# The last layer norm's inverse root computed on ScalarE and VectorE, and the last store issued as two DMAs, in an eight-core post-norm transformer block

## The chip, the cores and the metric

One Trainium2 chip, eight cores, the same program on each. The time is device microseconds of the slowest core, the median of several executions. A core has five engines with queues of their own: TensorE (PE), VectorE (DVE), ScalarE (ACT), GpSimd (POOL) and SyncE (SP), which only starts DMAs. They meet through semaphores alone: one engine's instruction increments, another's waits for a count.

## What is computed

A block of attention and a mixture of experts, each followed by a layer norm that is taken over the sum with its input:

```
def _layernorm(x, axis=-1, eps=1e-05):
    m = jnp.mean(x, axis=axis, keepdims=True)
    v = jnp.var(x, axis=axis, keepdims=True)
    return (x - m) / jnp.sqrt(v + eps)
...
    x = _layernorm(x + _L0_attn_ref(x, L0_attn_w_qkv, L0_attn_w_out), axis=-1)
    x = _layernorm(x + _L0_ffn_ref(x, L0_ffn_router_w, L0_ffn_w13, L0_ffn_w2), axis=-1)
```

The input has 4 x 1024 tokens of 128 numbers in float32. Attention has 16 heads of 8. The second half routes each token to 2 of 8 experts (silu of a gate times an up projection, 256 wide, and a down projection).

## The kernel before

Each core owns 512 tokens (half a sequence), as two groups of 256, and each group is two blocks of 128 tokens, one token to a partition. Attention comes first, for both groups, with TensorE, VectorE (row maxima) and ScalarE (exponentials) all busy. Then 16 expert steps run, eight for each group: TensorE makes gate and up, ScalarE the silu, VectorE two products, TensorE the down projection into psO. The order on every engine is written out by hand, as one list of instructions for each engine; what ties the lists together is semaphores.

A layer norm of a group is spread over the engines. VectorE's `statistics` (L911) takes bn_stats of each block, `moments` (L917) makes mean and variance of them in the tile moment, and `add_eps` (L923) adds epsilon to the two variances in place and increments var_ready. GpSimd's `root` (L422) raises the sum to the power -0.5 into var and increments root_ready. VectorE's `inverse_root` (L930, L931, L932) then does one Newton step on it, three operations on 128x2, and `norm1` or `norm2` (L1054) subtracts the mean and multiplies by the root, one instruction for each block. `link` and `settle` make VectorE wait for its own former instruction through the semaphore dve_step. There are four such norms: 0 and 1 after attention, 2 and 3 after the experts, for the two groups.

The end of the program is norm 3. ScalarE's `copy_y(1)` (L840) brings the sum of the first seven experts of group 1 out of PSUM, TensorE's `last_down` (L607, L610) adds the last expert and turns the result so that tokens lie on partitions, and then come `statistics2(1)`, `root(3)`, `inverse_root(3)` and `norm2(1)`, one after the other. When `norm2(g)` has done both blocks it increments out_ready, and SyncE stores the group's 128 KB in one DMA (L388), two in all, and waits for both (out_stored). A barrier of all engines closes the program (L164).

ScalarE reads its functions from a table that has to be loaded when the function changes set (ACT_TABLE_LOAD, placed by the compiler ahead of the first function of another set). The tile unread is written by activations whose only use is to have a table loaded early.

Of the kernel before, what the change touches and what calls it, by code (L numbers as in the profile page):

```python
# [27 lines left out]
P = 128  # L28
# [132 lines left out]
def post_ln_block(nc, head_rows, xT, xres, w_qkv, w_out, router_t, w13, w2, out):  # L161
    share_scratch = nc.dram_tensor("share_scratch", (GROUPS, NX * GT, P), F32).ap()

    with ExitStack() as ctx:  # L164
        def sb(name, shape, dt=F32):
            return ctx.enter_context(nc.sbuf_tensor(name, shape, dt))
# [4 lines left out]
        def sem(name):  # L171
            return ctx.enter_context(nc.semaphore(name))
# [37 lines left out]
        stats = sb("stats", [P, NORMS, 6])  # L210
        moment = sb("moment", [P, NORMS, 2])
        var = sb("var", [P, 2, NORMS])
        x1_sb = sb("x1_sb", [P, GT, E])
        x1T_sb = sb("x1T_sb", [P, G])
        x1T_hi = sb("x1T_hi", [P, GROUPS, G], F32R)
# [62 lines left out]
        h_done = sem("h_done")  # L278
        y_ready, y_copied, y_turned = sem("y_ready"), sem("y_copied"), sem("y_turned")
        out_ready, out_stored = sem("out_ready"), sem("out_stored")  # L280


        FIRST = [(QX[:, 0, :], psO[:, :], 0, 0), (KX[:, 0, 0:BANK], psM[:, :], 1, 0), (KX[:, 0, BANK:S], wide[1][:, 0:BANK], 1, 1)]
# [38 lines left out]
        @block.sync  # L322
        def _(sp):
            sp.dma_start(xT_sb[:, 0:BANK], xT[:, 0:BANK]).then_inc(x_in[0], 16)
            sp.wait_ge(qk_in, 16)
            sp.wait_ge(x_in[0], 16)
            sp.dma_start(xT_sb[:, BANK:S], xT[:, BANK:S]).then_inc(x_in[1], 16)
            sp.dma_start(w_v_sb[:, :], w_qkv[:, 2 * E:3 * E]).then_inc(v_in, 16)

            def load_expert(e):  # L330
                sp.dma_start(w13_in[:, e % WBUF, :], w13[e]).then_inc(experts_in[e], 16)
                sp.dma_start(w2_sb[:, e, :, :], w2[e].rearrange("(k p) h -> p k h", p=P)).then_inc(experts_in[e], 16)

            for e in range(2):
                load_expert(e)

            def load_shift(pg):

                g, pair = divmod(pg, PAIRS)
                slot, at = slot_of(pair)  # L340
                sp.wait_ge(shift_copied, pg + 1)
                row = slot * SLOT + TERMS
                first = QX[row:row + 1, at:at + 1, g * G:(g + 1) * G].bitcast(F32)
                sp.dma_start(bass.AP(first.tensor, first.offset, [[SLOT * DEPTH * OWN, 2], [P, GT], [1, P]]),
                             shift_sb[:, :].bitcast(F32)).then_inc(shift_in, 16)

            def spread_shares(g):

                sp.wait_ge(shares_copied, g + 1)
                sp.dma_start(share_scratch[g], shares_sb[:, :]).then_inc(shares_stored, 16)  # L350
                sp.wait_ge(shares_stored, (g + 1) * 16)
                for piece, (first, last) in enumerate(((0, FIRST_SHARES), (FIRST_SHARES, NX))):
                    row = share_scratch[g:g + 1, first * GT:last * GT, :].rearrange("o r p -> o (r p)")
                    sp.dma_start(share_in[:, g, first:last, :].rearrange("p e t -> p (e t)"),
                                 row.to_broadcast([P, (last - first) * G])).then_inc(shares_in[g][piece], 16)

            sp.wait_ge(kx_cleared, 1)
            sp.wait_ge(q_cleared, 1)
            for t in Q_TERMS:
                lay_q(sp, 0, t)  # L360
            for pg in range(PGS):
                load_shift(pg)
                if pg == 0:
                    for t in K_TERMS:
                        if K_PART[t] == 1:
                            lay_k(sp, 0, t)
                    for t in Q_TERMS:
                        lay_q(sp, 1, t)
                if pg == 1:
                    for t in K_TERMS:  # L370
                        lay_k(sp, 1, t)
                if pg == 2:
                    for e in range(2, WBUF):
                        load_expert(e)
                if pg == 4:
                    sp.dma_start(wout_sb[:, :], w_out).then_inc(weights_in, 16)
                    sp.dma_start(router_sb[:, :], router_t).then_inc(weights_in, 16)
                    sp.dma_start(xres_sb[:, :, :, :], xres.rearrange("p (g t h) -> p g t h", g=GROUPS, t=GT)).then_inc(xres_in, 16)
                if 3 <= pg < 3 + NX - WBUF:
                    e = WBUF + pg - 3  # L380

                    sp.wait_ge(w_split, e - WBUF + 1)
                    load_expert(e)
            for g in range(GROUPS):
                spread_shares(g)
            for g in range(GROUPS):
                sp.wait_ge(out_ready, g + 1)
                sp.dma_start(out[:, g * GT * E:(g + 1) * GT * E].rearrange("p (t h) -> p t h", t=GT),  # L388
                             out_sb[:, g, :, :]).then_inc(out_stored, 16)
            sp.wait_ge(out_stored, GROUPS * 16)  # L390

        @block.gpsimd
        def _(pool):

            nc.gpsimd.memset(ident[:, :], 0.0).then_inc(ident_step, 1)
            pool.wait_ge(ident_step, 1)
            nc.gpsimd.affine_select(out=ident[:, :], in_=ident[:, :], compare_op=ALU.not_equal, fill=1.0, base=0,
                                    pattern=[[-1, P]], channel_multiplier=1).then_inc(ident_ready, 1)
            nc.gpsimd.memset(KX[:, 1:DEPTH, :].rearrange("p a t -> p (a t)").bitcast(F32), -1.0).then_inc(kx_cleared, 1)
            nc.gpsimd.memset(VX[:, :, :, :], 0.0).then_inc(ident_step, 1)  # L400
            pool.wait_ge(ident_step, 2)
            nc.gpsimd.memset(VX[:, :, :, D:D + 1], 1.0).then_inc(vx_ready, 1)
            nc.gpsimd.memset(minus_half[:, :], -0.5)
            for e in range(NX):
                nc.gpsimd.memset(expert[:, e:e + 1], float(e))
            nc.gpsimd.memset(shares[:, :, :], 0.0).then_inc(constants_ready, 1)

            def low_part(i):

                pool.wait_ge(part_high, i + 1)  # L410
                pool.wait_ge(late_read, i + 1)
                nc.gpsimd.tensor_tensor(parts_of(i, 1), late_x[:, i, :], parts_of(i, 0).bitcast(F32), ALU.subtract).then_inc(part_low, 1)

            def low_weights(e):
                pool.wait_ge(w_high, e + 1)
                nc.gpsimd.tensor_tensor(w13_lo[:, e, :], w13_in[:, e % WBUF, :], w13_hi[:, e, :].bitcast(F32), ALU.subtract).then_inc(w_split, 1)  # L416

            def root(n):

                pool.wait_ge(var_ready, n + 1)  # L420
                blocks = slice(n * GT, (n + 1) * GT)
                nc.gpsimd.tensor_tensor(var[:, 0, blocks], moment[:, blocks, 1], minus_half[:, blocks], ALU.pow).then_inc(root_ready, 1)  # L422

            def low_tokens(g):
                pool.wait_ge(x1T_high, g + 1)
                nc.gpsimd.tensor_tensor(x1T_lo[:, g, :], x1T_sb[:, :], x1T_hi[:, g, :].bitcast(F32), ALU.subtract).then_inc(x1T_split, 1)

            for i in range(LATE_PARTS):
                low_part(i)
            for e in range(NX):  # L430
                low_weights(e)
            root(0)
            low_tokens(0)
            root(1)
            low_tokens(1)
            root(2)
            root(3)

        @block.tensor
        def _(pe):  # L440
# [285 lines left out]
        def _(act):  # L726
# [115 lines left out]
            for f in range(STEPS):  # L842
                silu(f)
                if f == 1:
                    copy_attT(1)
                if f == 5:
                    copy_x1T(1)
                if f == NX - 1:
                    copy_shares(1)
                if f == 6:  # L850
                    router_exps(1)
                if f == NX + 3:
                    copy_y(0)
            copy_y(1)

        @block.vector
        def _(dve):
# [67 lines left out]
            def inverse_root(n):  # L925
# [3 lines left out]
                inverse, factor = (var[:, m, blocks] for m in range(2))  # L929
                link(nc.vector.tensor_tensor(factor, inverse, inverse, ALU.mult))  # L930
                link(nc.vector.scalar_tensor_tensor(out=factor, in0=factor, scalar=-0.5, in1=moment[:, blocks, 1], op0=ALU.mult, op1=ALU.mult))  # L931
                link(nc.vector.scalar_tensor_tensor(out=inverse, in0=factor, scalar=1.5, in1=inverse, op0=ALU.add, op1=ALU.mult))  # L932

            def residual(g):
# [115 lines left out]
            def norm2(g):  # L1050
                dve.wait_ge(y_turned, (g + 1) * GT)
                for t in range(GT):
                    n = (GROUPS + g) * GT + t
                    last = nc.vector.tensor_scalar(out_sb[:, g, t, :], y_turned_in[g][t], moment[:, n, 0:1], var[:, 0, n:n + 1],  # L1054
                                                   ALU.subtract, ALU.mult)
                last.then_inc(out_ready, 1)

            def statistics2(g):
                for t in range(GT):
                    dve.wait_ge(y_turned, g * GT + (t + 1 if g else GT))  # L1060
                    statistics(GROUPS + g, y_turned_in[g][t], t)
                moments(GROUPS + g)
                add_eps(GROUPS + g)

            normalize(QUADS - 1)
            for f in range(STEPS):
# [22 lines left out]
            inverse_root(2)  # L1089
            norm2(0)  # L1090
            statistics2(1)
            inverse_root(3)
            norm2(1)


# [44 lines left out]
```

## Time and profile before

| | us |
|---|---|
| median of 3 runs | 155.9 (155.84 to 155.91) |
| the profiled execution | 155.63 |
| its span on the slowest core (first to last instruction) | 153.8 |
| spans of the eight cores | 152.9 to 153.8 |
| PE busy | 141.0 (92% of the span) |
| DVE busy | 119.9 (78%) |
| ACT busy | 99.3 (65%) |
| POOL busy | 25.7 (17%) |

The span is counted from the first to the last instruction of a core; 1.83 us of the profiled execution's time lie outside it. Busy shares are means over the whole span and say little of its last 6 us, where PE falls to nothing and the other engines work one after the other. The granted clock of TensorE was 0.993 to 1.000 on all cores.

### The profile page before, as it was taken

Reading aid. Unit: us, or ns where it says so; the run is one execution under the profiler, and the core shown is the slowest. Engines: PE = TensorE matmul, PEld = TensorE weight load, DVE = VectorE, ACT = ScalarE, POOL = GpSimd, SP = SyncE. Lnnn points to the kernel's source line nnn. Section 1 sums busy time; section 2 is a strip of 40 time slices with the busy share of each in tenths; the row PEclk is TensorE's granted clock in tenths of the full one; section 3 lists DMA queues with packets and bytes.
Section 4 is the critical chain, followed back from the end, with each engine's and each line's share of the span. In section 5 each row is a group of like instructions: output and inputs, shape, how many; then the busy total and the mean of one; then the engine's idle time right before and its main releaser. Section 6 shows DMA issues by size and latency. Waiting matters only on the chain.

```text
span 153.8 us, 4277 instructions; the slowest of 8 cores (152.9 to 153.8 us)
## 1 busy us (share of the span) xinstructions
PE 141.0 (92%) x1776; PEld 98.2 (64%) x1776; DVE 119.9 (78%) x215; ACT 99.3 (65%) x149; POOL 25.7 (17%) x36
## 2 busy tenths in 40 slices
PE   0798979999999999999999999999999999999960
PEld 0332556555665665655656665677899999999950
DVE  4059989898998989989999999845189895466763
ACT  3345458998998898897888787879732672323100
POOL 7913600320330330230000001010001100001000
PEclk9999999999999999999999999999999999999999
DMA  3571356373173300000000000000090004500011
GB/s 101 110 182 34 77 145 138 86 195 105 31 162 107 103 7 0 5 1 4 1 5 1 4 1 7 0 5 0 6 253 19 6 0 52 223 4 0 0 34 34
DMA packets 6290, 8.64 MB, mean 56 GB/s; under 512 B 992, under 2 KB 3776, under 8 KB 6272
## 3 DMA queue, kind: packets, MB, share of 16 engines
q1 hardware_dynamic: 5888, 7.99, 20.2%
q10 hardware_dynamic: 384, 0.40, 1.1%
q8 instruction: 14, 0.23, 0.6%
q14 instruction: 4, 0.03, 0.1%
HBM read 6.30 MB, written 0.28 MB: 43 GB/s over the span
## 4 chain that ended last, share of the span: by engine, by line
PE 70%; issue 11%; ACT 7%; DVE 4%; DMA 4%; POOL 1%; POOLq 0%; DVEq 0%; ACTq 0%
PE psO L515 19%; PE wide L499 11%; PE wide L480 10%; ACT probs L767 5%; PE psO L655 5%; PE wide L614 5%; PE wide L616 4%; PE wide L615 4%; DMA w_qk_sb<-w_qkv 2%; PE psM L556 2%; DMA KX<-k_parts 2%; DVE maxima L875 2%; PE psM L550 1%; PE psO L445 1%; PE wide L445 1%
## 5 line engine op out<-in xcount | busy, mean ns | idle before, releaser
L875 DVE TENSOR_REDUCE maxima<-wide 128x2 f32<-128x1024 f32 x64 | 77.5, 1222 | 5.7 <-PE wide L480 4.6
L767 ACT ACTIVATE probs<-wide 128x1024 f32<-128x1024 f32 x64 | 65.1, 1023 | 10.5 <-PE wide L499 8.7
L515 PE MATMUL psO<-probs,VX 128*32 128x128 f32 x1024 | 40.4, 278 | 0.0
L480 PE MATMUL wide<-KX,QX 32*128 32x512 f32 x128 | 31.8, 495 | 2.2 <-DMA KX<-k_parts 0.9
L515 PEld LDWEIGHTS psO<-probs,VX 128*32 128x32 f32 x1024 | 24.3, 109 | 13.0 <-issue 11.4
L499 PE MATMUL wide<-QX,KX 32*128 32x256 f32 x256 | 31.0, 325 | 0.0
L499 PEld LDWEIGHTS wide<-QX,KX 32*128 32x128 f32 x256 | 18.7, 183 | 10.3 <-issue 8.6
L835 ACT ACTIVATE silu_sb<-wide 128x512 f32<-128x512 f32 x16 | 9.6, 599 | 17.2 <-PE wide L616 17.1
L614 PE MATMUL wide<-x1T_hi,w_hi 128*128 128x256 f32 x64 | 20.6, 322 | 0.0
L480 PEld LDWEIGHTS wide<-KX,QX 32*128 32x128 f32 x128 | 11.9, 183 | 10.0 <-DVE KX L865 3.0
L616 PE MATMUL wide<-x1T_hi,w_lo 128*128 128x256 f32 x64 | 18.1, 283 | 0.0
L615 PE MATMUL wide<-x1T_lo,w_hi 128*128 128x256 f32 x64 | 18.1, 282 | 0.0
L416 POOL TENSOR_TENSOR w_lo<-w_in,w_hi 128x512 fp32r<-128x512 f32 x8 | 10.2, 1273 | 39.7 <-ACT w_hi L761 39.7
L1038 DVE TENSOR_TENSOR silu_sb<-wide,silu_sb 128x512 f32<-128x512 f32 x16 | 10.9, 689 | 7.5 <-PE wide L616 7.5
L655 PE MATMUL psO<-hT,w_sb 128*128 128x256 f32 x60 | 14.9, 378 | 0.0
L422 POOL TENSOR_TENSOR var<-moment,minus_half 128x2 f32<-128x2 f32 x4 | 2.8, 696 | 65.2 <-DVE moment L923 65.2
L614 PEld LDWEIGHTS wide<-x1T_hi,w_hi 128*128 128x128 f32 x64 | 12.2, 191 | 0.9 <-issue 0.6
L615 PEld LDWEIGHTS wide<-x1T_lo,w_hi 128*128 128x128 f32 x64 | 12.2, 191 | 0.2
L616 PEld LDWEIGHTS wide<-x1T_hi,w_lo 128*128 128x128 f32 x64 | 12.2, 190 | 0.0
L655 PEld LDWEIGHTS psO<-hT,w_sb 128*128 128x128 f32 x60 | 10.5, 190 | 1.0
L1047 DVE TENSOR_TENSOR hT<-silu_sb,share_in 128x512 f32<-128x512 f32 x16 | 11.1, 704 | 0.0
L445 PE MATMUL psO<-xT_sb,w_rows_sb 128*128 128x512 f32 x2 | 2.1, 1140 | 4.8 <-ACT w_rows_sb L735 4.8
(118 smaller groups left out, 108.9 us busy)
## 6 DMA issues: line engine op xcount, KB each, us to landing
w_in<-w SPq DMA_DIRECT2D x8, 256.0 KB, 3.4
share_in<-share_scratch SPq DMA_DIRECT2D x2, 768.0 KB, 5.8
w_sb<-w SPq DMA_DIRECT2D x8, 128.0 KB, 3.6
KX<-k_parts SPq DMA_DIRECT2D x3, 256.0 KB, 4.4
xT_sb<-xT SPq DMA_DIRECT2D x2, 256.0 KB, 3.5
share_in<-share_scratch SPq DMA_DIRECT2D x2, 256.0 KB, 4.3
QX<-q_parts SPq DMA_DIRECT2D x3, 128.0 KB, 2.4
KX<-k_parts ACTq DMA_DIRECT2D x2, 128.0 KB, 2.6
```

The costliest lines, as they stand in the source:

```text
L416: nc.gpsimd.tensor_tensor(w13_lo[:, e, :], w13_in[:, e % WBUF, :], w13_hi[:, e, :].bitcast(F32), ALU.subtract).then_inc(w_split, 1)
L480: last = nc.tensor.matmul(target[:, head * BANK:(head + 1) * BANK], QX[rows, at, token:token + P], KX[rows, at, half * BANK:(half + 1) * B ...
L499: last = nc.tensor.matmul(target[:, head * BANK + k * G:head * BANK + (k + 1) * G], KX[rows, at, keys], QX[rows, at, g * G:(g + 1) * G], s ...
L515: last = nc.tensor.matmul(psO[at:at + VCOLS, pg % 2 * P:(pg % 2 + 1) * P], VX[:, j * KT + k, 2 * pair + head, :], probs[:, n % PBUF, head ...
L614: nc.tensor.matmul(target, high, high_t, start=True, stop=False)
L615: nc.tensor.matmul(target, high, low_t, start=False, stop=False)
L616: return nc.tensor.matmul(target, low, high_t, start=False, stop=True)
L655: last = nc.tensor.matmul(y_bank, w2_sb[:, e, blk, :], hT[:, f % HBUF, blk, :], start=False, stop=(f in (NX - 1, STEPS - 2) and blk == BLO ...
L767: nc.scalar.activation(probs[:, n % PBUF].rearrange("p h t -> p (h t)"), wide[buffer_of("scores", n)][:, :], ACT.Exp, scale=SCALE).then_in ...
L875: nc.vector.tensor_reduce(maxima[:, pg % 2, half, :, tile], wide[buffer_of("maxima", m)][:, :].rearrange("p (h k) -> p h k", h=2), AX_X, A ...
L1038: nc.vector.tensor_tensor(silu, psB[f % BUFFERS][:, BANK:2 * BANK].rearrange("p (b t) -> p b t", b=BLOCKS), silu, ALU.mult).then_inc(up_us ...
L1047: nc.vector.tensor_tensor(hT[:, f % HBUF], silu_sb[:, f % SILUS], share_in[:, g, e, :].unsqueeze(1).to_broadcast([P, BLOCKS, G]), ALU.mult ...
```

## The change

The root of norm 3 leaves GpSimd. VectorE, as soon as mean and variance are there, increments a new semaphore (last_var_ready), and ScalarE takes the square root of variance plus epsilon, with epsilon as a bias from a small tile that GpSimd fills at the start (eps_sb). VectorE meanwhile adds epsilon into a tile of its own (last_var) for the Newton step, waits for ScalarE (deviation_ready), takes the reciprocal, and goes on with the three operations of the Newton step. So that the table of the square root is there, ScalarE runs one unread square root behind the last silu, ahead of `copy_y(1)`. The last group's store becomes two: SyncE stores the first block when it is normalized, ScalarE issues the DMA of the second and waits for it.

```diff
+        eps_sb = sb("eps_sb", [P, 1])
+        last_var = sb("last_var", [P, GT])
+        deviation = sb("deviation", [P, GT])
...
-            for g in range(GROUPS):
-                sp.wait_ge(out_ready, g + 1)
-                sp.dma_start(out[:, g * GT * E:(g + 1) * GT * E].rearrange("p (t h) -> p t h", t=GT),
-                             out_sb[:, g, :, :]).then_inc(out_stored, 16)
+            sp.wait_ge(out_ready, 1)
+            sp.dma_start(out[:, 0:GT * E].rearrange("p (t h) -> p t h", t=GT), out_sb[:, 0, :, :]).then_inc(out_stored, 16)
+            sp.wait_ge(out_ready, GROUPS)
+            sp.dma_start(out[:, GT * E:(2 * GT - 1) * E].rearrange("p (t h) -> p t h", t=GT - 1), out_sb[:, 1, 0:GT - 1, :]).then_inc(out_stored, 16)
             sp.wait_ge(out_stored, GROUPS * 16)
...
+            nc.gpsimd.memset(eps_sb[:, :], EPS).then_inc(eps_ready, 1)
...
             root(2)
-            root(3)
...
+            nc.scalar.activation(unread[:, :], zero_sb[:, 0:1], ACT.Sqrt)
             copy_y(1)
+            act.wait_ge(eps_ready, 1)
+            act.wait_ge(last_var_ready, 1)
+            nc.scalar.activation(deviation[:, :], moment[:, (NORMS - GT):NORMS, 1], ACT.Sqrt, bias=eps_sb[:, 0:1]).then_inc(deviation_ready, 1)
+            act.wait_ge(out_ready, GROUPS - 1 + GT)
+            act.dma_start(out[:, (GROUPS * GT - 1) * E:GROUPS * GT * E], out_sb[:, GROUPS - 1, GT - 1, :]).then_inc(late_stored, 16)
+            act.wait_ge(late_stored, 16)
...
+            def last_root():
+
+                blocks = slice(NORMS - GT, NORMS)
+                inverse, factor = (var[:, m, blocks] for m in range(2))
+                settle()
+                dve.sem_inc(last_var_ready, 1)
+                link(nc.vector.tensor_scalar(last_var[:, :], moment[:, blocks, 1], EPS, None, ALU.add))
+                dve.wait_ge(deviation_ready, 1)
+                link(nc.vector.reciprocal(inverse, deviation[:, :]))
+                link(nc.vector.tensor_tensor(factor, inverse, inverse, ALU.mult))
+                link(nc.vector.scalar_tensor_tensor(out=factor, in0=factor, scalar=-0.5, in1=last_var[:, :], op0=ALU.mult, op1=ALU.mult))
                 link(nc.vector.scalar_tensor_tensor(out=inverse, in0=factor, scalar=1.5, in1=inverse, op0=ALU.add, op1=ALU.mult))
...
-                last.then_inc(out_ready, 1)
+                    if g == GROUPS - 1 or t == GT - 1:
+                        last.then_inc(out_ready, 1)
...
                 moments(GROUPS + g)
-                add_eps(GROUPS + g)
+                if g < GROUPS - 1:
+                    add_eps(GROUPS + g)
...
-            inverse_root(3)
+            last_root()
```

On VectorE, the end of the list, before (names in brackets are the semaphores waited for; stats, moment and var are the norm's small tiles):

```order
L911 BN_STATS stats<-wide 128x6 [waits y_turned] x2
L917 BN_AGGR moment<-stats 128x2 [waits dve_step]
L917 BN_AGGR moment<-stats 128x2
L923 TENSOR_SCALAR moment<-moment 128x2 [waits dve_step]
L930 TENSOR_TENSOR var<-var 128x2 [waits root_ready]
L931 SCALAR_TENSOR_TENSOR var<-var,moment 128x2 [waits dve_step]
L932 SCALAR_TENSOR_TENSOR var<-var 128x2 [waits dve_step]
L1054 TENSOR_SCALAR out_sb<-wide,moment,var 128x128 [waits y_turned,dve_step]
```

The same stretch of VectorE's list now:

```order
L922 BN_STATS stats<-wide 128x6 [waits y_turned] x2
L928 BN_AGGR moment<-stats 128x2 [waits dve_step]
L928 BN_AGGR moment<-stats 128x2
L951 TENSOR_SCALAR last_var<-moment 128x2 [waits dve_step]
L953 RECIPROCAL var<-deviation 128x2 [waits deviation_ready,dve_step]
L954 TENSOR_TENSOR var<-var 128x2 [waits dve_step]
L955 SCALAR_TENSOR_TENSOR var<-var,last_var 128x2 [waits dve_step]
L956 SCALAR_TENSOR_TENSOR var<-var 128x2 [waits dve_step]
L1078 TENSOR_SCALAR out_sb<-wide,moment,var 128x128 [waits y_turned,dve_step]
```

The wait for GpSimd's root has become one for ScalarE's, with a reciprocal behind it; the increment of last_var_ready stands ahead of the addition of epsilon and has no row.

On ScalarE, the end of the list, before (silu_sb is the last expert's silu, yT_sb the copy that `last_down` waits for):

```order
L801 COPY shares_sb<-psM 16x128 [waits shares_stored,shares_turned]
L835 ACTIVATE silu_sb<-wide 128x512 [waits h_done,gate_ready] x4
L840 COPY yT_sb<-psO 128x256 [waits y_ready]
L835 ACTIVATE silu_sb<-wide 128x512 [waits h_done,gate_ready] x4
L840 COPY yT_sb<-psO 128x256 [waits y_turned,y_ready]
```

And now:

```order
L805 COPY shares_sb<-psM 16x128 [waits shares_stored,shares_turned]
L839 ACTIVATE silu_sb<-wide 128x512 [waits h_done,gate_ready] x4
L844 COPY yT_sb<-psO 128x256 [waits y_ready]
L839 ACTIVATE silu_sb<-wide 128x512 [waits h_done,gate_ready] x4
L858 ACT_TABLE_LOAD
L858 ACTIVATE unread<-zero_sb 128x1
L844 COPY yT_sb<-psO 128x256 [waits y_turned,y_ready]
L862 ACTIVATE deviation<-moment,eps_sb 128x2 [waits last_var_ready,eps_ready]
L864 DMA out<-out_sb 128x128 [waits out_ready]
```

One table load and one small activation stand ahead of the last copy, and the square root and a DMA behind it; no second load stands between the copy and the square root.

## Rows read from the trace of the kernel before

**Rows 1.** Chain that ended last, its end: start us, us, what

```profile
149.63 0.74 POOLq L164
...
150.98 0.41 DVE out_sb L1054
```

**Rows 2.** Timeline of the end: start us, us, engine line op out<-in, [idle before]

```profile
143.30 0.60 ACT L835 ACTIVATE silu_sb<-wide 128x512 f32<-128x512 f32 x1 [1.70 <-PE wide L616]
147.47 0.37 ACT L840 COPY yT_sb<-psO 128x256 f32<-128x256 f32 x1 [3.58 <-PE psO L655]
...
149.14 0.25 DVE L917 BATCH_NORM_AGGREGATE moment<-stats 128x2 f32<-128x6 f32 x2
149.42 0.17 DVE L923 TENSOR_SCALAR moment<-moment 128x2 f32<-128x2 f32 x1
149.67 0.69 POOL L422 TENSOR_TENSOR var<-moment,minus_half 128x2 f32<-128x2 f32 x1 [7.46 <-DVE moment L923]
150.40 0.16 DVE L930 TENSOR_TENSOR var<-var 128x2 f32<-128x2 f32 x1 [0.80 <-POOL var L422]
...
150.78 0.16 DVE L932 SCALAR_TENSOR_TENSOR var<-var 128x2 f32<-128x2 f32 x1
150.98 0.73 DVE L1054 TENSOR_SCALAR out_sb<-wide,moment,var 128x128 f32<-128x128 f32 x2
...
151.74 0.34 SPq L388 DMA_DIRECT2D out<-out_sb  x1
```

**Rows 3.** Waits of the DMA queue SP: waited for, us in total, times, longest

```profile
SPq L164 <- DMA out<-out_sb: 1.4, 1, 1.4
...
SPq L164 <- PEq L164: 0.2, 1, 0.2
```

**Rows 4.** Timeline, earlier small operations on ScalarE, VectorE and GpSimd, and one DMA issue

```profile
1.18 0.46 ACTq L728 DMA_DIRECT2D signs_sb<-head_rows  x1
...
6.96 0.78 ACT L744 ACTIVATE lift<-psO,signs_sb 128x512 fp32r<-128x512 f32 x1 [2.05 <-PE psO L445]
...
7.77 0.69 DVE L865 TENSOR_TENSOR QX<-psO,lift 128x512 fp32r<-128x512 f32 x1 [4.88 <-ACT lift L744]
...
13.35 1.26 POOL L412 TENSOR_TENSOR q_parts<-late_x,q_parts 128x512 fp32r<-128x512 f32 x1 [5.08 <-ACT late_x L757]
...
103.54 0.17 DVE L958 TENSOR_TENSOR prob<-ranked 128x16 f32<-128x16 f32 x1
...
103.75 0.22 ACT L796 ACTIVATE prob<-prob 128x16 f32<-128x16 f32 x1 [0.71 <-DVE prob L958]
...
104.96 0.17 DVE L992 RECIPROCAL weight<-weight 128x2 f32<-128x2 f32 x1
...
107.95 1.28 ACT L828 ACT_TABLE_LOAD   x1
109.24 0.20 ACT L828 ACTIVATE unread<-zero_sb 128x1 f32<-128x1 bf16 x1
```

**Rows 5.** Chain that ended last, at its start: a semaphore instruction of ScalarE

```profile
4.40 0.02 ACTq L732
```

**Rows 6.** DMA issues, part 6 of the page: KB each, median us to landing

```profile
KX<-k_parts ACTq DMA_DIRECT2D x2, 128.0 KB, 2.6
...
out<-out_sb SPq DMA_DIRECT2D x2, 128.0 KB, 1.7
...
KX<-k_parts SPq DMA_DIRECT2D x1, 128.0 KB, 2.7
...
share_scratch<-shares_sb SPq DMA_DIRECT2D x2, 8.0 KB, 1.5
```

**Rows 7.** DMA view from 152.4 to 153.2 us, 40 slices: last store's packets

```profile
DMA  0000000017294999799996999959162210000000
...
q1 hardware_dynamic: 144, 0.13, 48.6%
```

**Rows 8.** DMA view from 126.2 to 127.8 us: the 8 KB store's packets

```profile
q1 hardware_dynamic: 32, 0.01, 2.5%
```

More of the change, by code:

```diff
@@ L280, in post_ln_block @@
         out_ready, out_stored = sem("out_ready"), sem("out_stored")
+        eps_ready, last_var_ready, deviation_ready, late_stored = sem("eps_ready"), sem("last_var_ready"), sem("deviation_ready"), sem("late_stored")
         FIRST = [(QX[:, 0, :], psO[:, :], 0, 0), (KX[:, 0, 0:BANK], psM[:, :], 1, 0), (KX[:, 0, BANK:S], wide[1][:, 0:BANK], 1, 1)]
@@ L931, in inverse_root @@
                 link(nc.vector.scalar_tensor_tensor(out=factor, in0=factor, scalar=-0.5, in1=moment[:, blocks, 1], op0=ALU.mult, op1=ALU.mult))
+                link(nc.vector.scalar_tensor_tensor(out=inverse, in0=factor, scalar=1.5, in1=inverse, op0=ALU.add, op1=ALU.mult))
+            def last_root():
[8 more added lines that the diff above has]
+                link(nc.vector.scalar_tensor_tensor(out=factor, in0=factor, scalar=-0.5, in1=last_var[:, :], op0=ALU.mult, op1=ALU.mult))
                 link(nc.vector.scalar_tensor_tensor(out=inverse, in0=factor, scalar=1.5, in1=inverse, op0=ALU.add, op1=ALU.mult))
```

## The prediction

> **What bounds the kernel now.** I read the chain of waits first, at its end: GpSimd's root of the last norm and VectorE's last norm are pieces of the chain itself, not work beside it [rows 1]. Then I read the timeline of the last 6 us, engine by engine [rows 2]. The aggregates of mean and variance end at 149.14 + 0.25 = 149.39. From there nothing overlaps: epsilon on VectorE (149.42, 0.17), the root on GpSimd (149.67, 0.69), three operations of the Newton step on VectorE (from 150.40), the two blocks' normalization (150.98, 0.73, so to 151.71), and the store, issued at 151.74. The other cores' timelines show the same steps at the same distances. The third view is the queue of SyncE: after the issue (0.34, to 152.08) it waits 1.4 for the store to land, at about 153.44 (issue plus the 1.7 to landing), and 0.2 more at the closing barrier [rows 3, 6]; the span ends at 153.8. So whatever shortens the stretch from 149.39 to 153.44 shortens the program by the same amount, on all cores, and there is no other work there that could become late instead. TensorE, at 92% the busiest engine, has nothing to do with it.
>
> **The root.** Before, from the end of the aggregates to the first Newton operation: 150.40 - 149.39 = 1.01 us [rows 2]. After, the same stretch step by step.
> VectorE waits for its own aggregate: the gap that such a wait leaves before is 149.42 - 149.39 = 0.03. It increments last_var_ready by an instruction of its own. No row shows one on VectorE; the nearest is a semaphore instruction of ScalarE, 0.02 [rows 5]. It can't be below nothing; from above I bound it by a whole small VectorE operation with its gap, 0.16 + 0.03 = 0.19 [rows 2]. I take 0.02, since it moves no data.
> ScalarE starts: after VectorE's 128x16 subtraction (103.54 + 0.17 = 103.71) the exponential that waited for it began at 103.75, so 0.04 [rows 4].
> The square root of 128x2: an activation of one column took 0.20 [rows 4]. Its bias comes from a tile. The lift, with scale and bias from tiles, took 0.78 against 0.60 of a silu of the same 128x512 without them [rows 2, 4], so 0.18 for two, 0.09 for one: 0.20 + 0.09, rounded up to 0.30. If the operand costs nothing, 0.20.
> VectorE resumes: after the lift (6.96 + 0.78 = 7.74) it began at 7.77, so 0.03; the reciprocal of 128x2 took 0.17, and the wait for itself adds 0.03 [rows 4].
> Sum: 0.03 + 0.02 + 0.04 + 0.30 + 0.03 + 0.17 + 0.03 = 0.62, a gain of 0.39. With the dear semaphore instruction the gain is 0.22, with the free bias 0.49. Epsilon's addition for the Newton step (0.17) now runs on VectorE while ScalarE works: it ends near 149.65 and the square root near 149.78 and its use comes later still, so it is covered by 0.13; with the cover gone, each us that it ends after the square root delays the reciprocal by as much.
>
> **The table.** The last silu ends at 143.30 + 0.60 = 143.90 and the last copy waits for TensorE until 147.47: 3.57 idle on ScalarE [rows 2]. The load (1.28) and the unread activation (0.20) take 1.48 [rows 4], which leaves 2.1. The cost is nothing; if that cover were gone, every us of the load beyond 3.57 would delay the copy, last_down and all that follows by as much. The copy ran before under whichever table was active, and the order shows no load between it and the square root.
>
> **What else moves.** GpSimd's added memset falls into its list before 13.35, ahead of which it sat idle for 5.08 [rows 4]: nothing. The removed root was the last thing on GpSimd. Behind ScalarE's new wait for last_var_ready stands only its DMA; behind VectorE's wait for deviation_ready stands the rest of the norm, which is why the whole exchange counts. SyncE's last store now waits for the first block alone, and nothing stands behind it but its own end.
>
> **The store.** Before, 128 KB go out in one DMA, 1.7 from issue to landing [rows 6]. Its packets move from about 152.56 to 153.06 (slices of 0.02, from the ninth on [rows 7]), so 0.82 pass between issue and first byte, 0.50 with data, and 0.38 until it counts as landed. After, the last DMA carries half the bytes in packets of half the size: 128 of 512 B instead of 1 KB, with 16 small ones that signal the end. What one costs: 48.6% of 16 engines over 0.8 us is 6.22 us, for 144 packets 43 ns each [rows 7]; the 8 KB store had 16 packets of 512 B and 16 small ones, 2.5% of 16 engines over 1.6 us, 0.64 us or 20 ns each on average [rows 8]. An engine handles 8 data packets and a small one. If the small one costs nothing, a 512 B packet is 40 ns and a 1 KB one 48.6, and the half saves 8 x 8.6 = 0.07 us; if it costs the mean of 20, they are 20 and 46.1, and it saves 0.21. I take the middle, 0.14. The 8 KB store landed after 1.5, against 1.7 [rows 6], so a gain over 0.2 is not to be had from size, which agrees with the upper end. The first block's DMA is issued some 0.33 earlier, when the first of the two normalizations ends (0.41 after its start [rows 1]), and its data, half of 0.50, is nearly through when the second's begins. ScalarE's issue of a DMA took 0.46 at the start against 0.34 for this store on SyncE [rows 2, 4]; if all of that came on top, 0.12 is lost and the term goes to 0.07 - 0.12 = -0.05. I take 0.34, since all that an issue needs is the same. Term: 0.14, between -0.05 and 0.21. From landing to the end of the span I leave 0.36.
>
> On this point the Trainium skill speaks against the change. "DMA: Bandwidth & Descriptors", section "Issuing engines are not separate DMA queues", says that DMAs started by different engines run on the same 16 DMA engines and interleave, so that several issuers save only issue time. Its section "Anatomy of one DMA — SWDGE (gpsimd) path" gives about 2.0 us fixed and bytes over 436 GB/s: 2.3 us for 128 KB, where this trace measured 1.7, so its constant does not hold here; its slope would give 0.15 for 64 KB, an estimate from that page, and the same sum.
>
> **Sum.** 0.39 + 0.14 = 0.53, with bounds 0.17 to 0.70. The profiled execution took 155.63, 1.83 of it outside the span: 155.1 after. It lies 0.27 under the median of the runs, 155.9; against that median I forecast 155.9 - 0.53, so **155.4 us**, its own range 155.2 to 155.7. Differences under 0.2%, 0.31 us, can't be told from no change here.
>
> **The rivals.**
> *The store gives nothing and the exchange is dear* (0.20). The two DMAs share the 16 engines: if the second's packets queue behind the first's, the last byte leaves as late after the last normalization as before. For it: both go to the same engines, some 0.33 apart, with 0.25 of data each. Against: that leaves little overlap. With the dear semaphore instruction, only 0.22 remains: 155.7, no change that can be told. By the Trainium skill's section on issuing engines, cited above, it would go this way.
> *ScalarE's DMA lands late* (0.08), the one that ends slower. It is the only store to HBM that ScalarE issues, and its first DMA since 17 us. If it lands after 2.6, as its 128 KB rows do [rows 6], 0.9 is lost against 1.7: 155.9 - 0.39 + 0.90 = 156.4. It decides from 1.7 + 0.39 = 2.1 us on. Against it: SyncE took 2.7 for the same kind [rows 6], so the 2.6 belongs to that transfer and not to the engine.
> *More than the sum* (0.04): the bias free, the semaphore under 0.02 and the end of the program shorter without SyncE's 0.2 at the barrier [rows 3]: 155.1.
> *The change doesn't do what it says*: a second table load in front of the square root would add 1.28 to the path, 156.6; the order has none, and I give it nothing.
> The forecast keeps 0.68. Its lowest gains, under 0.31, add some 0.02 to "same", and the fourth rival goes to faster: faster 0.70, same 0.22, slower 0.08. The range takes the bounds of the sum, 155.2 to 155.7, and 0.2 on both sides, since the profiled execution and the median of one kernel lie 0.27 apart: 155.0 to 155.9. It leaves out the slower rival and little else.
>
> **What would show it.** The root: from the end of the last aggregates to the first Newton operation 0.62 instead of 1.01, with a square root of 0.30 between; more than 0.15 between the aggregate and ScalarE's start would be the semaphore instruction. The table: a load behind the last silu, and the last copy still waiting for TensorE's psO. The store: issues on SyncE and ScalarE 0.33 apart, the second landing 1.5 to 1.6 after its issue. The prediction is wrong if that landing takes over 2 us, if the copy starts later after the down projection than before, or if the end after the landing grows.

## The result, and the profile after

| | before | after |
|---|---|---|
| median of 6 runs, us | 155.77 (155.66 to 155.91) | 155.26 (155.08 to 155.52) |
| ratio, with 95% interval | 1 | 0.9965 (0.9954 to 0.9977) |
| the profiled execution, us | 155.63 | 155.30 |
| its span on the slowest core, us | 153.8 (core 0) | 153.5 (core 5) |
| end of the last aggregates to end of span, eight cores | 4.41 to 4.53, median 4.46 | 4.10 to 4.44, median 4.19 |

The program is 0.51 us faster (155.77 - 155.26), by the interval 0.36 to 0.72. The last line of the table is each core's span less the end of its last aggregates; it takes the scatter of the first 149 us out, which between cores is up to 1 us and so larger than the effect.

The chain of waits of the slowest core, from its last aggregates on (start us, us, what), answers to [rows 1] and to the middle of [rows 2]:

```profile
148.81 0.26 DVE moment L928 x2
149.07 0.03 issue
149.09 0.03 DVEq L950
149.12 0.02 issue
149.15 0.02 ACTq L861
149.16 0.05 issue
149.21 0.30 ACT deviation L862
149.51 0.03 issue
149.54 0.02 DVEq L952
149.56 0.04 issue
149.60 0.17 DVE var L953
149.78 0.02 issue
149.80 0.17 DVE var L954
```

GpSimd is gone from it, and ScalarE stands in its place. (In [rows 1] GpSimd's piece carries the line of the closing barrier, L164; that it is the root follows from [rows 2], where the root ran in the same 0.7 us and VectorE waited for it.) From the end of the aggregates (148.81 + 0.25 in the timeline, 149.06) to the first Newton operation (149.80) are 0.74 us, against 1.01 before [rows 2]. What is new in such a chain are the pieces with a q: instructions that do nothing but wait or increment. L950 is the increment on VectorE, L861 a wait on ScalarE ahead of the root, L952 a wait on VectorE ahead of the reciprocal. Where an instruction has to wait for two semaphores, one of the waits has become an instruction of its own. Each of the three takes 0.02 or 0.03 and has 0.02 to 0.05 of issue behind it. A fourth is not on the chain: the normalization too has two names in its brackets in the order, and its extra wait, L1075, ran at 150.2, while the last Newton operation worked.

```profile
150.19 0.17 DVE var L956
150.37 0.03 issue
...
L1075 DVEq EVENT_SEMAPHORE  x2: 21/21/21, 146.6 to 150.2; - x2
```

The gap ahead of the normalization is 0.03, as between operations with one wait.

The timeline of ScalarE, of TensorE's last products and of the two queues on the same core (start us, us, engine line op, [idle before]):

```profile
143.59 1.28 ACT L858 ACT_TABLE_LOAD   x1
...
144.88 0.20 ACT L858 ACTIVATE unread<-zero_sb 128x1 f32<-128x1 bf16 x1
...
146.94 1.05 PE L611 MATMUL wide<-w_sb,hT 128*128 128x128 f32 x8
147.14 0.37 ACT L844 COPY yT_sb<-psO 128x256 f32<-128x256 f32 x1 [2.06 <-PE psO L659]
...
147.83 0.61 PE L614 MATMUL wide<-ident,yT_sb 128*128 128x128 f32 x4
...
150.39 0.73 DVE L1078 TENSOR_SCALAR out_sb<-wide,moment,var 128x128 f32<-128x128 f32 x2
150.83 0.34 SPq L393 DMA_DIRECT2D out<-out_sb  x1
151.15 0.35 ACTq L864 DMA_DIRECT2D out<-out_sb  x1
```

The load and the unread activation lie in the idle time; the copy still waits for TensorE, 2.06 after the activation where it waited 3.58 [rows 2]. The two last DMAs are issued 0.32 apart. The DMA view of this core from 151.4 to 152.6 us (slices of 0.03, then the DMA's size and landing) has both:

```profile
DMA  0000000135879998622347879896522210000000
...
q1 hardware_dynamic: 144, 0.07, 19.7%
q10 hardware_dynamic: 144, 0.07, 19.1%
...
out<-out_sb ACTq DMA_DIRECT2D x1, 64.0 KB, 1.9
```

The first DMA's packets are nearly through when the second's begin (the dip in the middle). A packet costs 19.7% of 16 engines over 1.2 us, 3.78 us over 144, or 26 ns, where it was 43 [rows 7]. Yet ScalarE's half landed 1.9 us after its issue on this core, 0.2 later than the whole 128 KB before. On the eight cores its landing was 1.6 four times, 1.7, 1.8 twice and 1.9.

### The profile page after: what moved, and what is told of

Its sections match the earlier page's. It is cut to its first block, busy times and chain, and to the rows that moved or that the text cites. A ratio compares the mean times of both kernels' runs of the same rounds, so it can differ in the third digit from the quotient of the medians.

```text
span 153.5 us, 4286 instructions; the slowest of 8 cores (152.4 to 153.5 us)
## 1 busy us (share of the span) xinstructions
PE 141.2 (92%) x1776; PEld 98.4 (64%) x1776; DVE 120.0 (78%) x216; ACT 101.1 (66%) x152; POOL 25.0 (16%) x36
## 4 chain that ended last, share of the span: by engine, by line
PE 76%; ACT 7%; issue 6%; DVE 4%; DMA 4%; POOL 1%; DVEq 0%; ACTq 0%; POOLq 0%
PE psO L519 19%; PE wide L503 11%; PE wide L484 10%; PE psO L659 8%; PE wide L618 5%; ACT probs L771 5%; PE wide L619 5%; PE wide L620 5%; DMA w_qk_sb<-w_qkv 2%; PE psM L560 2%; DMA KX<-k_parts 2%; DVE maxima L886 2%; PE psM L554 1%; PE psO L449 1%; PE wide L449 1%
## 5 line engine op out<-in xcount | busy, mean ns | idle before, releaser
L427 POOL TENSOR_TENSOR var<-moment,minus_half 128x2 f32<-128x2 f32 x3 | 2.1, 697 | 57.8 <-DVE moment L934 57.8
```

## The experiments

Two theories stood at the start. A: the whole gain that has a place is the root, 0.27, and the store gives nothing, since the landing did not shorten on the slowest core; the rest is scatter. B: the store is worth its forecast as well. A ratio is always to the kernel before, run on the same chip.

**The root alone**

```diff
-            act.wait_ge(out_ready, GROUPS - 1 + GT)
-            act.dma_start(out[:, (GROUPS * GT - 1) * E:GROUPS * GT * E], out_sb[:, GROUPS - 1, GT - 1, :]).then_inc(late_stored, 16)
-            act.wait_ge(late_stored, 16)
...
+            for g in range(GROUPS):
+                sp.wait_ge(out_ready, g + 1)
+                sp.dma_start(out[:, g * GT * E:(g + 1) * GT * E].rearrange("p (t h) -> p t h", t=GT),
+                             out_sb[:, g, :, :]).then_inc(out_stored, 16)
...
```

> The root on ScalarE alone; the last group's 128 KB go out in one DMA of SyncE as before the change. Theory A (from the two traces: the exchange took 0.74 us instead of 1.01 and the last landing stayed at 1.6 to 1.9 us after its issue): the whole measured gain that has a place is the root, so this runs 0.27 us faster than the kernel before, ratio 0.998, about 155.5. Rival B (the store as forecast saves 0.14 or more, beside the root): also 155.5 here, but then the store alone gains too. Rival C (the gain sits ahead of the end of the program, by a shift of the start): this gains less than 0.1.

Measured: 0.9988 (0.9980 to 0.9997), 0.19 us. In its trace the normalization starts 1.33 or 1.34 after the aggregates on all cores, 1.59 before.

**The store alone** (the kernel before, with the two DMAs of the diff)

```diff
-                last.then_inc(out_ready, 1)
+                    if g == GROUPS - 1 or t == GT - 1:
+                        last.then_inc(out_ready, 1)
...
+            act.wait_ge(out_ready, GROUPS - 1 + GT)
+            act.dma_start(out[:, (GROUPS * GT - 1) * E:GROUPS * GT * E], out_sb[:, GROUPS - 1, GT - 1, :]).then_inc(late_stored, 16)
+            act.wait_ge(late_stored, 16)
```

> The store in two DMAs on two queues alone; GpSimd's root as before. Theory A: no gain, within 0.1 us of the kernel before (ratio 0.999 to 1.001), the second DMA landing 1.6 to 1.9 us after its issue as 128 KB did after 1.7. Rival B: 0.14 to 0.24 us faster, about 155.55, with a landing of 1.5 to 1.6 on all cores. Rival C: as much faster as the full change, 0.4 to 0.5, since both differ from before in the list of ScalarE.

Measured: 0.9998 (0.9989 to 1.0007): nothing, as A has it, though the interval reaches to a gain of 0.17, so that the 0.14 of B is not ruled out. ScalarE's DMA landed after 1.6 to 1.8 us.

**Both last DMAs on SyncE**

```diff
-            act.wait_ge(out_ready, GROUPS - 1 + GT)
-            act.dma_start(out[:, (GROUPS * GT - 1) * E:GROUPS * GT * E], out_sb[:, GROUPS - 1, GT - 1, :]).then_inc(late_stored, 16)
+            sp.wait_ge(out_ready, GROUPS - 1 + GT)
+            sp.dma_start(out[:, (GROUPS * GT - 1) * E:GROUPS * GT * E], out_sb[:, GROUPS - 1, GT - 1, :]).then_inc(late_stored, 16)
...
```

> The full change, but SyncE issues both of the last two DMAs. The first issue takes 0.34 us and the second block is normalized 0.32 us after the first, so the second issue would start about 0.04 us later than ScalarE's does. Theory A: the same time as the full change within 0.1 us, ratio to the kernel before about 0.9965. If a queue of its own is what counts, 0.2 us or more slower than the full change; if ScalarE's queue is the dearer one, 0.1 faster, with a landing of 1.5 to 1.6.

Measured: 0.9982 (0.9970 to 0.9993), some 0.2 us slower than the full change, though the intervals overlap. The timeline of SyncE on its slowest core:

```profile
151.06 0.34 SPq L393 DMA_DIRECT2D out<-out_sb  x1
151.45 0.43 SPq L395 DMA_DIRECT2D out<-out_sb  x1
```

The second issue starts 0.39 after the first and takes 0.43; on two queues these were 0.32 and 0.35. So 0.07 of later start and 0.08 of longer issue. From the last normalization to the end of the span the cores took 2.25 in the median, against 2.12 and 2.06 in the two traces of the full change. The second queue is worth about 0.15: more than the 0.04 that I expected of it.

**One wait for each instruction** (with one store)

```diff
-                step(last)
+                if n < 2 * GROUPS - 1:
+                    step(last)
+                else:
+                    last.then_inc(last_var_ready, 1)
...
-                settle()
-                dve.sem_inc(last_var_ready, 1)
-                link(nc.vector.tensor_scalar(last_var[:, :], moment[:, blocks, 1], EPS, None, ALU.add))
+                dve.wait_ge(last_var_ready, 1)
+                step(nc.vector.tensor_scalar(last_var[:, :], moment[:, blocks, 1], EPS, None, ALU.add))
...
-            copy_y(1)
             act.wait_ge(eps_ready, 1)
+            copy_y(1)
             act.wait_ge(last_var_ready, 1)
```

> The root on ScalarE with one wait for each instruction on the path: the last aggregate increments last_var_ready itself, the wait for epsilon stands ahead of the last copy, and VectorE does not wait for the sum of epsilon ahead of the reciprocal; one store of 128 KB by SyncE. Theory A (semaphore instructions of their own cost 0.05 to 0.06 each on this path: increment, ScalarE's second wait, VectorE's second wait): aggregate to first Newton operation 0.58 to 0.62 instead of 0.74, 0.15 faster than root_only, ratio to before about 0.997. Rival: such an instruction is covered by the hop between the engines; then 0.72 to 0.74 as in the full change and no difference to root_only.

Measured: 0.9974 (0.9965 to 0.9982), 0.2 us better than root_only. The chain on its slowest core:

```profile
149.17 0.26 DVE moment L925 x2
149.43 0.02 issue
149.45 0.30 ACT deviation L862
149.75 0.02 issue
149.78 0.18 DVE var L952
149.95 0.02 issue
149.98 0.17 DVE var L953
```

All three pieces with a q are gone, and aggregate to first Newton operation is 149.98 - 149.43 = 0.55. The three of them cost 0.74 - 0.55 = 0.19, or 0.06 each in the mean: shown, not covered by the hops. The 0.55 is 0.07 under what the prediction had summed (0.62), which knew of one such instruction and had priced it at 0.02. In this trace, though, the 128 KB landed after 1.9 to 2.1 us on six cores and after 1.7 on two; to that the last experiment comes back.

**The full change again**

> The full change once more, for comparison with the others on one chip. Theory A (the root is worth 0.27 us at the end of the program and the split store nothing; what the first comparison showed beyond that, 0.51, was scatter between its few runs): ratio to before 0.998 to 0.9988, like the root alone. Rival D (the split store does gain 0.2 when the root is the faster one): 0.9965 again.

Measured: 0.9970 (0.9959 to 0.9980). Together with 0.9965 this is some 0.3 us better than the root alone (0.28 and 0.36 by the ratios, 0.2 by the medians), so theory A falls in its second half: beside the faster root the split store does gain. Why the store alone showed nothing stays open; the intervals allow one and the same gain of about 0.15 in both places. In the trace the end after the normalization took 2.01 to 2.07 on six cores, and 2.16 and 2.26 on cores 2 and 3.

**One wait for each, and the split store**

```diff
 (the full change, with the edits of "One wait for each instruction")
```

> The root with one wait for each instruction on the path, as in lean_one (0.44 us less from the last aggregate to the normalization than before, by its trace), with the split store on two queues in place of one store. In lean_one the 128 KB landed 1.9 to 2.1 us after the issue on six cores, against 1.7. Theory A: ratio 0.997, as lean_one within 0.1 us. Rival D: 0.2 us faster than lean_one, 0.996, with landings of 1.6.

Measured: 0.9964 (0.9951 to 0.9977), 0.16 us better than with one store, within the intervals.

**Without the Newton step**

```diff
-                step(nc.vector.tensor_scalar(last_var[:, :], moment[:, blocks, 1], EPS, None, ALU.add))
                 dve.wait_ge(deviation_ready, 1)
                 link(nc.vector.reciprocal(inverse, deviation[:, :]))
-                link(nc.vector.tensor_tensor(factor, inverse, inverse, ALU.mult))
-                link(nc.vector.scalar_tensor_tensor(out=factor, in0=factor, scalar=-0.5, in1=last_var[:, :], op0=ALU.mult, op1=ALU.mult))
-                link(nc.vector.scalar_tensor_tensor(out=inverse, in0=factor, scalar=1.5, in1=inverse, op0=ALU.add, op1=ALU.mult))
```

> lean_one without the Newton step: the reciprocal of ScalarE's root is used as it is, and epsilon is not added a second time; the three operations of about 0.2 us each leave the path. The step that it leaves out refines the root. Both theories of the tail: from aggregate to normalization 0.56 us instead of 1.15, so 0.59 faster than lean_one and 1.0 than before, ratio about 0.9935. If the landing of the store stretches as in lean_one (1.9 to 2.1), some 0.2 of it is lost: 0.9948.

Measured: 0.9928 (0.9915 to 0.9941), 1.1 us under before and 0.7 under lean_one by the ratios; aggregate to normalization 0.63 instead of 1.15, so 0.52 by the chain. The step cost as much as the whole change gained: what remains on such a chain is worth as much a look as what was replaced. What it is worth in precision no run here tells. The 0.63 is 0.07 over what was expected, and the chain of the slowest core says why:

```profile
149.17 0.02 DVEq L950
149.19 0.04 issue
```

With the addition of epsilon gone, the reciprocal has two waits again, and one is a piece of its own (0.09 from root to reciprocal, 0.03 in lean_one). No run removed it.

**The table loaded on the path**

```diff
-            nc.scalar.activation(unread[:, :], zero_sb[:, 0:1], ACT.Sqrt)
```

> The full change without the unread square root behind the last silu: the table load then stands behind the wait for last_var_ready, on the path. If the load costs its row, 1.28, and nothing more: from aggregate to normalization 1.33 + 1.28 - 0.05 = 2.56, the program 1.25 slower than the full change, ratio to before about 1.006. If a switch of the table costs 2.66 (Trainium skill, ScalarE: Activation LUTs, What ACT_TABLE_LOAD costs, an estimate from that page): 2.6 slower, ratio 1.015. If the load is started early, whatever the order shows: no difference.

Measured: 1.0069 (1.0054 to 1.0085), about 1.5 us slower than the full change. The chain of its slowest core:

```profile
149.34 0.02 ACTq L860
149.35 0.03 issue
149.38 1.28 ACT L861
150.66 0.01 issue
150.68 0.30 ACT deviation L861
```

The load takes the 1.28 of [rows 4] and stands on the path: it starts behind L860, the wait for last_var_ready that had become an instruction of its own, and the normalization starts 2.61 after the aggregates instead of 1.33. The 2.66 of the Trainium skill (ScalarE: Activation LUTs, What ACT_TABLE_LOAD costs) is not what this switch cost: the trace has 1.30 from the load's start to the root's. The 0.2 between the 1.5 of the timings and the 1.28 is within the intervals.

**Three loads behind the last silu**

```diff
-            nc.scalar.activation(unread[:, :], zero_sb[:, 0:1], ACT.Sqrt)
...
+            for at, func in enumerate((ACT.Sqrt, ACT.Silu, ACT.Sqrt)):
+                nc.scalar.activation(unread[:, at:at + 1], zero_sb[:, 0:1], func)
```

> The full change with three unread activations behind the last silu in place of one, square root, silu, square root, so that the table is loaded three times there: 3 x (1.28 + 0.20) and small gaps, some 4.5 us from the end of the silu, against the 3.57 us that ScalarE has until the last copy. If the cover is what the idle time of the copy showed: the copy starts 0.9 us later after the down projection than before, and the program is 0.9 slower than the full change, ratio to before about 1.003. If a load takes longer than its row (2.66 by the Trainium skill, ScalarE: Activation LUTs, What ACT_TABLE_LOAD costs, an estimate from that page): some 5 us slower. If the copy needs nothing of the table's load: no difference.

Measured: 1.0014 (1.0004 to 1.0023), 0.7 to 0.75 us slower than the full change, not 0.9. ScalarE, TensorE and the aggregates on its slowest core:

```profile
143.05 0.60 ACT L839 ACTIVATE silu_sb<-wide 128x512 f32<-128x512 f32 x1 [1.71 <-PE wide L620]
143.66 1.28 ACT L859 ACT_TABLE_LOAD   x1
...
148.07 0.35 ACT L844 COPY yT_sb<-psO 128x256 f32<-128x256 f32 x1
...
148.48 0.71 PE L614 MATMUL wide<-ident,yT_sb 128*128 128x128 f32 x4 [0.40 <-ACT yT_sb L844]
...
149.56 0.25 DVE L929 BATCH_NORM_AGGREGATE moment<-stats 128x2 f32<-128x6 f32 x2
```

The copy starts 4.42 after the silu's end (148.07 - 143.65) where it was 3.57, so 0.85 late as reckoned. From the silu's end to the end of the aggregates it is 6.16 (149.81 - 143.65), on all cores 6.16 or 6.17, against 5.49 before (149.39 - 143.90, [rows 2]). So the path grew by 0.67, which is the 0.7 of the timings: of the 0.85 the copy had 0.18 to spare, and the cover of the load is 3.57 + 0.18 = 3.75 us. The 0.40 that TensorE is shown idle for the copy is less than the delay: in the full change the same four products (L614) started at 147.83, 0.16 before the shown end of the eight ahead of them (146.94 + 1.05), so they start 0.56 late here, and they take 0.71 instead of 0.61.

**The best of both**

```diff
 (lean_two, without the Newton step)
```

> The root with one wait for each instruction, without the Newton step (which it leaves out), and the split store on two queues. From the aggregates to the normalization 0.63 us as in lean_no_newton, and the store as in lean_two. If the split store is worth 0.1 to 0.2 beside one store: ratio to before 0.9915 to 0.992, 154.4 to 154.5. If it is worth nothing: 0.9928 as lean_no_newton.

Measured: 0.9916 (0.9903 to 0.9930), 154.54 us, 1.2 us under the kernel before and 0.75 under the full change. Its chain on core 6, one of the two slowest: aggregates to 149.28, root at 149.30, reciprocal at 149.69, normalization at 149.90. The piece of lean_no_newton ahead of the reciprocal is in it too.

**Who lands late**

> lean_one once more, for its trace alone. In the traces so far with one last store, the time from the end of the last normalization to the end of the span was 2.09 to 2.20 us on cores whose neighbour (cores 0 and 1, 2 and 3, 4 and 5, 6 and 7) had its last aggregates 0.25 us or more earlier or later, and 2.2 to 2.5 on both cores where the two came within 0.15. Theory E (two neighbours that store at the same moment land later): the same division here. Rival: the long ones fall without regard to the neighbour, or all cores have the same.

The kernel of "One wait for each instruction" once more. Its trace, core 6, then 7, then 0, then 1: the last aggregates (timeline) of each:

```profile
148.88 0.25 DVE L925 BATCH_NORM_AGGREGATE moment<-stats 128x2 f32<-128x6 f32 x2
...
148.81 0.25 DVE L925 BATCH_NORM_AGGREGATE moment<-stats 128x2 f32<-128x6 f32 x2
...
149.11 0.25 DVE L925 BATCH_NORM_AGGREGATE moment<-stats 128x2 f32<-128x6 f32 x2
...
148.36 0.25 DVE L925 BATCH_NORM_AGGREGATE moment<-stats 128x2 f32<-128x6 f32 x2
```

The landing of the last 128 KB after its issue (minimum, median, maximum) on core 6, 7 and 0:

```profile
DMA to landing us min/median/max: 1.9/1.9/1.9
...
DMA to landing us min/median/max: 2.0/2.0/2.0
...
DMA to landing us min/median/max: 1.7/1.7/1.7
```

Cores 6 and 7 are 0.07 apart and land after 1.9 and 2.0; cores 0 and 1 are 0.75 apart and land after 1.7 both. Cores 2 and 3 (0.30) and 4 and 5 (0.54) also land after 1.7. From the last normalization to the end of the span: 2.39 and 2.35 on the near pair, 2.09 to 2.20 on the six others. This is theory E's division, in the one trace that was taken to test it; the rule was found in the four others. Over all five traces with one last store (20 pairs): in the 6 pairs at most 0.13 apart 2.25 to 2.53, mean 2.35; in the 12 pairs 0.25 or more apart 2.09 to 2.20, mean 2.14; of the two between, the one 0.15 apart is long (2.44 and 2.49) and the one 0.18 apart short (2.13 and 2.21). No core of one kind reaches into the other. Pairing the cores otherwise does not divide them: with core 0 beside core 2, 1 beside 3 and so on, those at most 0.15 apart have 2.11 to 2.53 and those 0.25 or more apart 2.09 to 2.39. The DMA view of core 6 and of core 0, each from 0.80 after the issue (slices of 0.03):

```profile
DMA  0729996999989563110000000000000000000000
...
DMA  0649979999989573200000000000000000000000
```

The packets of the late store go out as fast as the others. The lateness comes behind them: over the five traces the landing follows the end of the last packet by 0.34 to 0.39 us on the 24 far cores and by 0.41 to 0.70 on the 14 of the pairs at most 0.15 apart, while the packets take 0.52 to 0.61 on both kinds. Times of two cores are counted from each one's own first instruction, so their distance holds only as far as they start together; the clean division says that they nearly do. The split store in seven traces is less orderly: 2.00 to 2.38 (mean 2.16) for 9 near pairs, 2.01 to 2.31 (mean 2.10) for 14 far ones. So with the split store near pairs are 0.19 shorter than with one, far ones 0.04. That two halves of neighbours collide less, and that neighbours meet in the memory they write to, is how I read it and is not shown: no run held two cores apart on purpose.

## Why the prediction was right

**Where the time is.** The end of the program is a chain with no other work beside it, and what shortened it showed in the time: each of the experiments on the root moved the program by what its chain says, within the intervals (root_only 0.26 by the chain and 0.19 by the timings, lean_one 0.44 and 0.40, lean_no_newton 0.96 and 1.1).

**The root.** Forecast 0.39, measured 0.27. The step that was off is the sum's terms between the engines: 0.02 for one semaphore instruction and 0.04 and 0.03 for the hops. The trace has 0.15 from aggregate to ScalarE's start instead of 0.09, and 0.09 from ScalarE to the reciprocal instead of 0.03, because there are three such instructions: two I had not seen, since a wait for two semaphores splits in two, though the rows of the order show two names in the brackets. The root itself was 0.30 in the chain (forecast 0.30), the reciprocal with its gap 0.20 (0.20). This agrees with the 0.09 that I took from the lift for the bias operand; no run took the bias away, so the 0.09 itself is not shown.

**The table.** Right in its cost of nothing and in the 1.28 if it were uncovered. The step "every us of the load beyond 3.57 would delay the copy, last_down and all that follows by as much" fails by a little: it delayed the copy by as much, but what follows by 0.18 less.

**The store.** Forecast 0.14. The packets were as reckoned: the middle of its two cases, 30 ns for a packet of data and 10 for a small one, makes 28 in the mean, and 26 were measured. The landing of 1.5 to 1.6 came only in part: four of the eight cores had 1.6, 0.1 under the 1.7 of before, and the others up to 1.9, a scatter that the forecast did not have. By timings the store's worth is 0.03 alone, 0.28 and 0.36 beside the root, and 0.16 and 0.19 beside the two leaner roots. The intervals of these differences, combined, reach 0.14 to 0.3 either way, so one worth of about 0.15 fits them all; that the faster root makes the store worth more is not shown. From the last normalization to the end of the span the 40 cores of the traces with one last store took 2.22 in the mean and the 56 with two on two queues 2.13, which makes it 0.09. The rival that the two DMAs stand in each other's way did not come on the core shown: the dip between their packets is in the DMA view. Nor did ScalarE's issue take 0.46: it took 0.35, and its landing was not that of its earlier transfers, 2.6. The Trainium skill's sentence that several issuers save only issue time (DMA: Bandwidth & Descriptors, Issuing engines are not separate DMA queues) agrees: what one queue cost was issue time, 0.07 of later start and 0.08 of longer issue. Against a landing of 1.6 these 0.15 are small, but they are as much as the forecast gave the whole store. The 2.3 us that the prediction compares with 1.7 is, by the title of the section that it names, a figure of GpSimd's path; these stores are SyncE's and ScalarE's, so that the constant misses here says nothing of it.

**The sum.** 0.53 forecast, 0.51 measured in the first comparison and 0.43 in the second (155.72 - 155.29). That the sum came out so near is in part luck. The root gave 0.12 less than its term. In the two traces the end of the program, from the last aggregates on, is some 0.3 shorter than before (0.27 and 0.34, from the medians of the cores: 4.46 before, 4.19 and 4.12); the traces do not place the rest of the 0.51 and 0.43, and the intervals reach down to 0.36 and 0.31. The time itself, 155.26, is 0.14 under the 155.4, since the kernel before came to 155.77 over six runs and not to the 155.9 that the forecast started from; and the range of 155.0 to 155.9 held the time of no change as well.

## What to carry to other kernels

At the end of a program, where engines only hand over to one another, count the semaphores in the brackets of each instruction: every wait beyond the first, and every increment not hung on a working instruction, cost 0.06 us on this path, and all three could be removed without changing the work. An extra wait whose turn comes while the engine still works, as the one of the normalization, cost nothing. Before moving a step to a faster engine, ask whether the step behind it is needed; the Newton step cost 0.52 by the chain. A table load can be hidden in an engine's idle time, if the first function of the new set is called there and not where its result is wanted.

## What the runs showed that I had not expected

In the five traces with one last store, the store of 128 KB landed 0.2 us later where the neighbouring core ended its last aggregates at most 0.13 us before or after (2.35 against 2.14 from the last normalization to the end), and the delay lies behind the last packet, not in the packets. So the end of this kernel has a scatter between cores that no change to one core's work explains, and in any one trace a change of 0.2 us can be hidden or doubled by it.
